# Attention 1's query projection as three products of rounded parts

## The edit

From batch 1 on, a query product becomes three float32r ones: high weight by high `xn`, low weight by high `xn`, high weight by low `xn`. ScalarE makes the high part of `xn` in steps 1 and 3 (after the exponentials, ahead of the key copies and the query copies), and GpSimd the low part in the same steps (after `low_query` and `add_output`). TensorE waits for the low part (`xn_split`) before the first query tile of a half. `q` and `xn` lie in the memory of `q_lo` and `xn_lo`, so `q` has four slots now. The head mask is loaded without its repeats along the keys and broadcast in the multiplication.

```diff
-        mask = sb("mask", [P, HT1, NK1])
+        mask = sb("mask", [P, HT1])
...
-        xn = sb("xn", [P, CT1, D])
-        q = sb("q", [P, 2, HALF_N])
+        at = -(-nc.sbuf_base // 32) * 32
+        xn_lo = sb("xn_lo", [P, CT1, D], F32R)
+        q_lo = sb("q_lo", [P, TILES, HALF_N], F32R)
+
+        q = nc.alloc_sbuf_tensor_at("b_q", [P, TILES, HALF_N], F32, offset=at + CT1 * D * 4)
+        xn = nc.alloc_sbuf_tensor_at("b_xn", [P, CT1, D], F32, offset=at)
+        xn_hi = sb("xn_hi", [P, CT1, D], F32R)
+        wq_hi = sb("wq_hi", [P, CT1, S], F32R)
+        wq_lo = sb("wq_lo", [P, CT1, S], F32R)
...
 # GpSimd
+            def low_xn(b, h):
+                cols = slice(h * HALF_N, (h + 1) * HALF_N)
+                for t in range(TT):
+                    pool.wait_ge(xn_high, xn_index(b, h) + t + 1)
+                    nc.gpsimd.tensor_tensor(xn_lo[:, t, cols], xn[:, t, cols], plain(xn_hi)[:, t, cols], ALU.subtract
+                                            ).then_inc(xn_split, 1)
...
                 ob, t, h = output_of(b, k)
+                if (b, k) == (-1, TILES - 1):
+                    pool.wait_ge(weight_high, 1)
+                    nc.gpsimd.tensor_tensor(wq_lo[:, :, :], wqT[:, :, :], plain(wq_hi)[:, :, :], ALU.subtract
+                                            ).then_inc(weight_split, 1)
                 if real(ob):
                     add_output(outputs, ob, t, h)
                     outputs += 1
+                if k == 1 and b >= 0 and real(b + 1):
+                    low_xn(b + 1, 1)
+                if k == 3 and real(b + 2):
+                    low_xn(b + 2, 0)
...
 # TensorE, query(a, k, dt)
-                if dt == 0:
+                if dt == 0 and a == 0:
                     pe.wait_ge(x2_norm.normed, 4 * a + 2 * h + 2)
+                elif dt == 0:
+                    pe.wait_ge(weight_split, 1)
+                    pe.wait_ge(xn_split, xn_index(a, h) + 2)
...
+                    nc.tensor.matmul(bank, wq_hi[:, dt, rows], xn_hi[:, dt, cols], start=(dt == 0), stop=False)
+                    nc.tensor.matmul(bank, wq_lo[:, dt, rows], xn_hi[:, dt, cols], start=False, stop=False)
+                    last = nc.tensor.matmul(bank, wq_hi[:, dt, rows], xn_lo[:, dt, cols], start=False, stop=(dt == CT1 - 1))
...
 # VectorE, normalise_x2(b, h)
                     dve.wait_ge(query_full, TILES * (b - 1) + 2 * h + 2)
+                    if b > 1:
+                        dve.wait_ge(xn_split, xn_index(b - 1, h) + 2)
...
 # ScalarE
+            def high_xn(b, h):
+                cols = slice(h * HALF_N, (h + 1) * HALF_N)
+                for t in range(TT):
+                    act.wait_ge(x2_norm.normed, 4 * b + 2 * h + t + 1)
+                    nc.scalar.copy(xn_hi[:, t, cols], xn[:, t, cols]).then_inc(xn_high, 1)
...
+            nc.scalar.copy(wq_hi[:, :, :], wqT[:, :, :]).then_inc(weight_high, 1)
+            high_xn(1, 0)
...
                 if real(b):
                     exponential(b, k, 2)
                     exponential(b, k, 3)
+                if k == 1 and real(b + 1):
+                    high_xn(b + 1, 1)
+                if k == 3 and real(b + 2):
+                    high_xn(b + 2, 0)
                 if k % 2 == 0 and real(sb_):
                     high_reciprocals(sb_, sh_)
                 if k == 1 and real(b + 1):
                     high_keys(b + 1)
                 if real(b + 1):
                     copy_query(b + 1, k)
```

More of the change, by code:

```diff
@@ L1771, in attn1_stage @@
         spread = sb("spread", [P, CT1, 2, P], F32R)
-        xn = sb("xn", [P, CT1, D])
-        q = sb("q", [P, 2, HALF_N])
+        at = -(-nc.sbuf_base // 32) * 32
[6 more added lines that the diff above has]
+        wq_lo = sb("wq_lo", [P, CT1, S], F32R)
         q_hi = sb("q_hi", [P, TILES, HALF_N], F32R)
-        q_lo = sb("q_lo", [P, TILES, HALF_N], F32R)
         q_stack = sb("q_stack", [P, PAIRS1, D], F32R)
@@ L1814, in attn1_stage @@
         psB_full, o_ready = sem("psB_full"), sem("o_ready")
+        xn_high, xn_split = sem("xn_high"), sem("xn_split")
+        weight_high, weight_split = sem("weight_high"), sem("weight_split")
         out_full, y_ready, added = sem("out_full"), sem("y_ready"), sem("added")
@@ L1838, in scored_tile, with xn_index @@
             return (b + 1, k - 1) if k else (b, TILES - 1)
+        def xn_index(b, h):
+            return 2 * (2 * (b - 1) + h)
         @block.sync
@@ L1915, in block_keys @@
                 for t in range(CT1):
-                    nc.gpsimd.tensor_tensor(kbd[:, b % 2, t], mask[:, :, :], keys[:, t, :].unsqueeze(1).broadcast_to([P, HT1, NK1]),
+                    nc.gpsimd.tensor_tensor(kbd[:, b % 2, t], mask[:, :].unsqueeze(2).broadcast_to([P, HT1, NK1]), keys[:, t, :].unsqueeze(1).broadcast_to([P, HT1, NK1]),
                                             ALU.mult).then_inc(kbd_ready, 1)
@@ L1921, in low_query @@
                 pool.wait_ge(q_ready, TILES * a + k + 1)
-                nc.gpsimd.tensor_tensor(q_lo[:, k, :], q[:, k % 2, :], plain(q_hi)[:, k, :], ALU.subtract
+                nc.gpsimd.tensor_tensor(q_lo[:, k, :], q[:, k, :], plain(q_hi)[:, k, :], ALU.subtract
                                         ).then_inc(q_lo_ready, 1)
@@ L1970, in query @@
                         pe.wait_ge(q_ready, TILES * a + k)
-                last = nc.tensor.matmul(query_bank(a, k), wqT[:, dt, t * P:(t + 1) * P], xn[:, dt, h * HALF_N:(h + 1) * HALF_N],
-                                        start=(dt == 0), stop=(dt == CT1 - 1))
+                bank, rows, cols = query_bank(a, k), slice(t * P, (t + 1) * P), slice(h * HALF_N, (h + 1) * HALF_N)
+                if a == 0:
+                    last = nc.tensor.matmul(bank, wqT[:, dt, rows], xn[:, dt, cols], start=(dt == 0), stop=(dt == CT1 - 1))
+                else:
+                    nc.tensor.matmul(bank, wq_hi[:, dt, rows], xn_hi[:, dt, cols], start=(dt == 0), stop=False)
+                    nc.tensor.matmul(bank, wq_lo[:, dt, rows], xn_hi[:, dt, cols], start=False, stop=False)
+                    last = nc.tensor.matmul(bank, wq_hi[:, dt, rows], xn_lo[:, dt, cols], start=False, stop=(dt == CT1 - 1))
                 if dt == CT1 - 1:
@@ L2271, in copy_query @@
                 act.wait_ge(query_full, n + 1)
-                if n >= 2:
-                    act.wait_ge(q_lo_ready, n - 1)
+                if a:
+                    act.wait_ge(q_lo_ready, n - TILES + 1)
                 if a:
@@ L2276, in copy_query @@
                     act.wait_ge(scores_full, 4 * (n - TILES + 1))
-                for dst in (q[:, k % 2, :], q_hi[:, k, :]):
+                for dst in (q[:, k, :], q_hi[:, k, :]):
                     last = nc.scalar.activation(dst, query_bank(a, k), ACT.Identity, bias=bq[:, t:t + 1])
@@ L2650, in attn1_tables @@
     block = (row[:, None] // HD1 == 2 * pair + odd) * HD1 ** -0.5
-    lay = {"head_mask": np.broadcast_to(block[:, :, None], (P, HT1, NK1))}
+    lay = {"head_mask": block}
     rows = (row[:, None] // HD1 % 2 == np.arange(2)) * HD1 ** -0.5
```

## The computation

```python
x = x + jnp.tanh(g_xattn[1]) * _L1_xattn_ref(_layernorm(x, axis=-1), ctx_4096, ctx_4096, ...)

def _L1_xattn_ref(query, key, value, Wq, bq, Wk, bk, Wv, bv, proj_k, proj_v, Wm, bm):
    q = _conv1x1(query, Wq, bq)          # einsum('od,bdn->bon', W, x) + b, Wq is 256 x 256
    k = einsum('bdn,nk->bdk', _conv1x1(key, Wk, bk), proj_k)
    v = einsum('bdn,nk->bdk', _conv1x1(value, Wv, bv), proj_v)
    q, k, v = (a.reshape(b, HD, H, -1) for a in (q, k, v))      # 16 heads of 16
    scores = jnp.einsum('bdhn,bdhk->bhnk', q, k) / HD ** 0.5
    prob = jax.nn.softmax(scores, axis=-1)
    x = jnp.einsum('bhnk,bdhk->bdhn', prob, v)
    return _conv1x1(x.reshape(b, HD * H, -1), Wm, bm)
```

## Baseline

| what | before |
| --- | --- |
| median of 3 runs | 1400.88 us (1398.37 to 1401.57) |
| profiled execution, its own time | 1393.51 us |
| its span | 1391.7 us |
| granted TensorE clock, whole span | 0.977 of full speed |
| TensorE matmul busy | 1304.1 us, 94% |
| VectorE, ScalarE, GpSimd busy | 892.0, 688.3, 347.6 us |
| attention 1, first to last query product | 1020.5 to about 1265 us of the span |
| 1160 to 1190 us: TensorE, VectorE, ScalarE, GpSimd busy | 29.98, 25.12, 19.41, 13.83 us |

### One profiled run, no edit

How to read it: one execution, slowest core, us unless ns; L and a number is a source line. 1 busy time by engine, 2 the same in 40 slices (tenths; PEclk the granted TensorE clock), 3 DMA queues, 4 the chain that set the end, 5 groups by cost and what they waited for, 6 DMA issues and landing times. The chain is left out here.

```text
span 1391.7 us, 25721 instructions
## 1 busy us (share of the span) xinstructions
PE 1304.1 (94%) x9723; PEld 1036.1 (74%) x9731; DVE 892.0 (64%) x1444; ACT 688.3 (49%) x1762; POOL 347.6 (25%) x403
## 2 busy tenths in 40 slices
PE   6999789999999999977999999999969999998498
PEld 6999789999999999855888888888834554554244
DVE  4452368778787786764232346558856688886897
ACT  4222067887787878863010201003326666665396
POOL 0000024132231340111110104214233444443224
PEclk9999899999999999998999999999989999999799
DMA  6752473745647549755454535112246444444123
GB/s 227 240 180 80 117 187 81 212 121 165 175 119 208 155 98 214 155 174 184 158 182 164 184 133 216 32 60 65 80 108 141 107 106 105 104 103 94 61 107 136
DMA packets 138319, 192.69 MB, mean 138 GB/s; under 512 B 31816, under 2 KB 101576, under 8 KB 137313
## 3 DMA queue, kind: packets, MB, share of 16 engines
q1 hardware_dynamic: 138208, 191.16, 47.5%
HBM read 95.92 MB, written 35.29 MB: 94 GB/s over the span
## 5 line engine op out<-in xcount | busy, mean ns | idle before, releaser
L1263 ACT ACTIVATE a_prob<-a_psS,a_negmax 128x256 f32<-128x256 f32 x512 | 237.7, 491 | 92.5 <-DVE a_negmax L1153 91.9
L989 PE MATMUL a_psQ<-a_xT_hi,wide 128*128 128x256 f32 x912 | 175.5, 291 | 0.0
L1153 DVE TENSOR_REDUCE a_negmax<-a_psS 128x4 f32<-128x1024 f32 x128 | 153.4, 1199 | 25.4 <-PE a_psS L1013 25.2
L1490 PE MATMUL m_psY<-wide,m_a_hi 128*128 128x512 f32 x512 | 160.0, 394 | 6.8 <-DVE m_a_lo L1538 6.8
L1490 PE MATMUL m_psY<-w_ffn,m_a_hi 128*128 128x512 f32 x512 | 158.3, 390 | 0.0
L1280 ACT COPY a_probT<-a_psT 128x512 f32<-128x512 f32 x208 | 115.4, 604 | 54.4 <-PE a_psT L1022 54.2
L989 PEld LDWEIGHTS a_psQ<-a_xT_hi,wide 128*128 128x128 f32 x912 | 139.6, 190 | 0.1
L1022 PE MATMUL a_psT<-ident,a_prob 128*128 128x128 f32 x1024 | 133.7, 274 | 0.0
L989 PE MATMUL a_psQ<-a_xT_lo,wide 128*128 128x256 f32 x456 | 128.0, 281 | 0.0
L1490 PEld LDWEIGHTS m_psY<-wide,m_a_hi 128*128 128x128 f32 x512 | 97.3, 190 | 27.7 <-DVE m_a_lo L1538 7.0
L1022 PEld LDWEIGHTS a_psT<-ident,a_prob 128*128 128x128 f32 x1024 | 115.6, 141 | 0.9 <-issue 0.8
(11 more groups left out here) (248 smaller groups left out, 2670.0 us busy)
## 6 DMA issues: line engine op xcount, KB each, us to landing
a_q_stack<-a_q_hi SPq DMA_DIRECT2D x128, 128.0 KB, 3.0
a_q_stack<-a_q_lo SPq DMA_DIRECT2D x128, 128.0 KB, 2.6
b_q_stack<-b_q_hi SPq DMA_DIRECT2D x128, 128.0 KB, 2.4
c_raw<-lay_ctxT SPq DMA_DIRECT2D x16, 512.0 KB, 4.6
rows<-in_x SPq DMA_DIRECT2D x8, 1024.0 KB, 5.1
scratch_o<-rows SPq DMA_DIRECT2D x16, 512.0 KB, 3.2
m_x<-in_x SPq DMA_DIRECT2D x8, 1024.0 KB, 6.1
scratch_x<-m_x SPq DMA_DIRECT2D x8, 1024.0 KB, 5.1
```

The lines of the kernel that those rows point to most:

```text
L989: last = nc.tensor.matmul(bank[:, 0:S], w[:, kt, t * P:(t + 1) * P], a[:, u, kt, :], start=(kt == 0 and w is wq.hi and a is xT_hi), stop=( ...
L1153: nc.vector.tensor_reduce(negmax[:, n % 2, :], psS[:, bank:bank + 2, :].rearrange("p a (j k) -> p (a j) k", k=S), AX_X, ALU.max, negate=Tr ...
L1263: last = nc.scalar.activation(prob[:, n % 2, j, :], psS[:, 2 * (n % 2) + j // 2, (j % 2) * S:(j % 2 + 1) * S], ACT.Exp, bias=negmax[:, n % ...
L1490: last = nc.tensor.matmul(psY[:, 2 * t + h, :], a[:, u, kt, rows_t], m[:, kt, cols], start=(kt == 0 and a is a_hi and m is w.hi), stop=(kt ...
```

## Timing with the edit

Change in run time: +0.64%.

| | before | after |
| --- | --- | --- |
| median | 1397.89 us (16 runs, 1395.02 to 1404.64) | 1406.93 us (16 runs, 1401.93 to 1411.4) |
| ratio after / before | | 1.0064, 95% interval 1.0052 to 1.0076 |
| span of the profiled execution | 1391.7 us | 1401.2 us |
| granted TensorE clock, whole span | 0.977 | 0.976 |
| GpSimd busy | 347.6 us | 377.2 us |

The kernel became 0.64% slower, some 9 us. The traced executions took 1393.51 and 1403.0 us by themselves, each some 4 us under its median, so their difference is near that of the medians. The loss lies inside attention 1: the last query product starts at 1272.28 us of the span instead of 1263.09.

The account below looks back on a forecast made before the run. TensorE was taken to bound steady attention 1, busy 29.98 of 30 us; two chain delays less cheaper products gave about +14, less 1.5 to 2 for the first batch, so +12 us: 1412.5 us, range 1403 to 1419.

Parts of the forecast that it names:

- a float32 query product takes about 1.75 us, six rounded ones 1.4: Attention 1, TensorE: each of 28 query tiles takes 0.3 us less, 8 to 9 us if nothing else waits.
- a chain now runs from the query of step 1 to that of step 2 and from step 3 to step 0: Attention 1: GpSimd's late low part of x links these queries, whose distances were the short ones, 7.56 us.
- step 2 begins its query 2.2 us late: Attention 1, step 1 to 2: low part ready at 1190.3, query formerly started at 1188.09; counted seven times.
- from step 3 it is 0.7 us late: Attention 1, step 3 to 0: without key copies the chain takes 8.4 us against 7.6; counted six times.
- the first batch has no add in the chain, which takes off 1.5 to 2 us: Attention 1, first batch: chain without GpSimd's add, so 1.5 to 2 us less total delay.
- The sum: Attention 1: 7 x 2.2 + 6 x 0.7 - 14 x 0.35, about +14; less the first batch's deduction, +12 us expected.
- The forecast's way to the other side: Attention 1: chain shorter, or its delay fills existing TensorE waits; saving of 8 us stays, 1392.5 us; chance of faster 0.10.
- The rival that the extra work itself is the cost: Attention 1, from the experiments: added ScalarE and GpSimd work slows the stage; no chance given in the prediction.
- The smaller head mask: Mask loaded without repeats: claimed to be off the path; no size given.

## Looking back

### Why the prediction was right on the direction, and which terms were mis-sized

The main cause of the measured outcome: TensorE waits for the low part of `x`, because GpSimd makes it last in the same step, behind `low_query` (the subtraction for the query) and the add of an output tile, and the query of the next step needs it. With every added instruction kept in its place and only that wait taken away (the third product read the high part once more) the kernel took 1392.25 us against 1398.94 before; with the wait, 1406.93 against 1397.89. The wait is worth 6.7 + 9.0 = 15.7 us, and the cheaper products less what else the change costs are the 6.7. The traces say much the same: from the first of the 28 query products concerned to the last it was 219.87 us before, 228.77 with the wait and 214.06 without it.

- Forecast: a float32 query product takes about 1.75 us, six rounded ones 1.4, so 0.3 us less for each of 28 tiles. It held. The product frees TensorE after 1.48 us instead of 1.81, and the distances that wait for nothing new fell from 8.86 and 8.93 us to 8.60.
- Forecast: a chain now runs from the query of step 1 to that of step 2 and from step 3 to step 0. It held. These two distances grew, from 7.56 to 9.17 and from 7.70 to 8.09 us. With the low part made before the add (the addition of an output tile to the stream), one GpSimd instruction of 1.26 us less in the chain, the first fell to 7.95 and the kernel took 1395.14 us against 1398.94; with the low part made first of all it took 1395.71.
- Forecast: step 2 begins its query 2.2 us late. This term was too large: 1.6 us. The prediction added durations that overlap in the rows: ScalarE starts each instruction some 0.1 us before the last one's end is shown, so that the new copies, the keys and the query copies end 3.97 us behind the query start and not 4.3. And the add was put at 1.3 to 1.7 us, from a row of 1.71 that stood partly beside the two instructions in which VectorE makes the low part of the keys; in the changed kernel it runs clear of them, in 1.26 us.
- Forecast: from step 3 it is 0.7 us late. Also too large: 0.4 us. The chain was put at 8.4 us and took 8.09, as GpSimd's subtraction for the query, add and low part start 1.25, 1.23 and 2.6 us ahead of what follows each, where 1.4, 1.3, 2.6 and 0.2 of gaps were counted; and the old distance was 7.70 us where 7.6 was taken.
- Forecast: the first batch has no add in the chain, which takes off 1.5 to 2 us. This step failed. The chain was shorter there, 7.98 us and not 9.17, but so was the old distance, 6.13 us and not 7.56, because TensorE has no output projection in that step yet. The delay was 1.85 us, more than in the later batches. What the missing add did spare is the wait from step 3 to step 0: there the first batch is 0.3 us shorter than before.
- The sum. The prediction's terms make 15.4 + 4.2 - 4.9 = 14.7 us, less 1.5 to 2 for the first batch, and it wrote +12. In the traces the seven distances from step 1 to 2 grew by 11.6 us in all, the six from step 3 to 0 by 1.7, and the fourteen others fell by 4.4: +8.9, and the medians say +9.0. The two delays were mis-sized, by 3.8 and 2.5 us, and the saving by 0.5; the first batch's deduction, which the traces do not bear out, happened to make up for a part. Of the 5.6 us between the time forecast, 1412.5, and the time measured, 1406.93, 3.0 are the starting value: three runs of the kernel before had a median of 1400.88, sixteen have 1397.89.
- The forecast's way to the other side, that the chain's delay only fills waits that TensorE has anyway, did not come true: TensorE had 228.25 busy us of 232 before the change, from 1048 to 1280 us of the span.
- The rival that the extra work itself is the cost falls: with all of it done and the query left as one float32 product (of the rounded `x`) the kernel took 1400.12 us against 1398.94.
- The smaller head mask was put at nothing. GpSimd's two instructions that read it became shorter, 1.04 us each instead of 1.27, and no distance between queries shows it; it was in every variant and was not measured by itself.

Within the 9.17 us, ScalarE's copies ahead of the query copy account for 1.05 us. Moving them behind it alone gave only 8.94 us and a kernel at 1406.82 us: GpSimd's subtraction for the query and add then ran together with VectorE's key instructions and all of them grew, the two on GpSimd by 0.36 and 0.46 us. With those moved as well, the distance was 8.09 us, but the kernel still took 1407.02 us: the key instructions now held up a maximum, and the next distance rose from 8.60 to 9.47 us, in the first batch to 10.36.

What stays open: why VectorE and GpSimd slow each other in the amounts seen was not isolated, and neither was how often the short stretch at a low clock between 1060 and 1072 us of the span, seen in the traces of three of the variants, comes in unprofiled executions.

### What to carry to other kernels

When a saturated engine is given cheaper work by preparing its operand elsewhere, follow the new operand to its last producer and add up that producer's queue from the event that starts it; here its position in that queue decided, not how busy the engine was. GpSimd was busy for 102 of 180 us and its low part still came 1.5 us late, of which taking one add out of its way gave back 1.2. Look at each step of the pipeline's first round too, since both the chain and the time that it has to fit into are different there. Take the durations of such a chain from rows in which the neighbours stand as they will after the change, and measure it as distance between starts.

### What the runs showed of the hardware

VectorE's two-input key instructions and GpSimd's subtractions and adds lengthen each other. These lines give the shortest, median and longest of one instruction in ns (then first and last start), first in the changed kernel and then with ScalarE's copies moved behind the query copies.

```profile
L2195 DVE SCALAR_TENSOR_TENSOR b_kT<-b_krep,b_row_mask,b_kT x16: 734/739/744, 1034.6 to 1258.0; 32x512 fp32r<-32x512 f32 x16
```

```profile
L2195 DVE SCALAR_TENSOR_TENSOR b_kT<-b_krep,b_row_mask,b_kT x16: 736/743/1779, 1035.8 to 1256.1; 32x512 fp32r<-32x512 f32 x16
...
L1934 POOL TENSOR_TENSOR b_q_lo<-b_q,b_q_hi x32: 1272/1283/1801, 1027.0 to 1273.2; 128x512 fp32r<-128x512 f32 x32
```

Alone the VectorE instruction takes 739 ns with hardly any spread; beside GpSimd one takes up to 1779. The Trainium skill, "SBUF — State Buffer", section "SBUF: two separate sides", says that VectorE, when it has two SBUF inputs, and GpSimd take turns on a shared port pair, which the first holds for its whole instruction. The traces agree in that either engine is the longer one, VectorE by up to 1.04 us and GpSimd's low_query by up to 0.5 us. In the steady part two key instructions, low_query and an add end 3.57 us after the first of them starts; nearly alone, in the changed kernel, the pair on VectorE takes 1.40 us and the two on GpSimd 2.56. So they run almost one after the other, though not wholly.

TensorE's granted clock fell to 0.50 (1.2 GHz) for about 3 us in the first batch of the kernel that makes the low part first, after a wait of 1.19 us. The same place shows that the length of the wait does not foretell it: before the third query product of the first batch TensorE stood idle for 1.55 us in the changed kernel and went on at 1.00, with matmuls 0.23 us apart, and it stood idle for 1.57 us in the kernel with the low part between low_query and the add and went on at 0.50, with matmuls 0.43 apart. In later batches of the changed kernel waits of 1.52 to 1.60 us left the clock at 1.00. What set the two apart was not found.
